# Two first products of the last experts issued inside the last feed-forward, with the second weights' low parts and the recurrence's last norm moved

## What was changed

- TensorE's transposes of sequence 0's coefficients move from ahead of the last feed-forward to ahead of its third product; the fourth layer's first products of steps 0 and 1 are issued ahead of its third and fourth products, and no longer after it.
- VectorE weighs step 0 ahead of the third layer's last adding (`add_ffn`).
- GpSimd takes the second weights' low parts ahead of adding sequence 6.
- The third layer's last norm moves into the first sequence of the fourth: its moments behind step 3 (VectorE), its power behind step 3 (GpSimd), its applying from step 3 to step 5 (ScalarE). The last adding stays at step 5 (GpSimd).

```diff
@@ fourth layer, gpsimd
                     r.split_x(pool, b + 1, 1 - p)
+                if first and i == 3:
+                    before.last_power(pool)
                 if first and i == 5:
                     before.last_add(pool)
@@ fourth layer, scalar
-                if first and i == 3:
+                if first and i == 5:
                     before.last_apply(act)
@@ fourth layer, tensor
+    EARLY = 2
+
+    def first_products(pe, i):
+        if i == 0:
+            pe.wait_ge(weights_loaded, weights_count)
+            pe.wait_ge(front.filled, 3)
+            pe.wait_ge(low_bits_done, 1)
+        first_product_of(pe, 0, 0, i, True)
...
             for i in range(STEPS):
-                first_product_of(b, p, i, first)
+                if not first or i >= EARLY:
+                    first_product_of(pe, b, p, i, first)
...
-        pe.wait_ge(weights_loaded, weights_count)
-        pe.wait_ge(front.filled, 3)
-        pe.wait_ge(low_bits_done, 1)
@@ fourth layer, vector (weigh is moved out of vector, else the same)
+    def first_weigh(dve):
+        weigh(dve, 0, 0, True)
...
             for i in range(STEPS):
-                weigh(b, i, first)
+                if not first or i >= 1:
+                    weigh(dve, b, i, first)
+                if first and i == 3:
+                    before.last_moments(dve)
@@ third layer, gpsimd
         for b in range(SEQS):
             body(b)
+        next_stage().second_low(pool)
         add(SEQS - 2)
-        next_stage().second_low(pool)
+
+    def last_power(pool):
         norm_3.take_power(pool, SEQS - 1)
@@ third layer, tensor
             for f in range(FCH + LAG):
                 if f < FCH:
                     if f >= 2:
+                        if b == SEQS - 1:
+                            if f == 2:
+                                r.move_parts(pe, 0)
+                            next_stage().first_products(pe, f - 2)
                         pe.wait_ge(relu_done, b * FCH + f - 1)
...
-            if after == 0:
-                r.move_parts(pe, 0)
             ffn(b)
@@ third layer, vector
             if after == 0:
                 r.choose(dve, 0)
+                next_stage().first_weigh(dve)
             add_ffn(b)
...
-        moments_3(SEQS - 1)
+
+    def last_moments(dve):
+        dve.wait_ge(out3_done, 2 * SEQS)
+        norm_3.take_moments(dve, SEQS - 1, lambda t: out3[(SEQS - 1) % 2][:, t, :])
```

More of the change, by code:

```diff
@@ L1483, in scalar, with first_product_of @@
         norm_out.apply(act, LAST, lambda t: yn[:, t, :], last_tile, tiles=FIRST_HALF)
-    def tensor(pe):
[L1486 to L1494, removed]
+    def first_product_of(pe, b, p, i, first):
+        if not first or i >= HIDDEN:
+            pe.wait_ge(weighed_done, b * STEPS + i + 1 - HIDDEN)
+        elif i == HIDDEN - 1:
+            pe.wait_ge(before.tanh_g_done, SEQS)
+        if i == 0:
+            pe.wait_ge(r.x_low_done, b + 1)
+        r.product(pe, b, p, hidden_bank[i % HIDDEN][:, :], high["w1"][:, i, :], low["w1"][:, i, :])\
+         .then_inc(first_product, 1)
+    EARLY = 2
+    def first_products(pe, i):
+        if i == 0:
+            pe.wait_ge(weights_loaded, weights_count)
+            pe.wait_ge(front.filled, 3)
+            pe.wait_ge(low_bits_done, 1)
+        first_product_of(pe, 0, 0, i, True)
+    def tensor(pe):
         def biases(b, p, first, second):
@@ L1578, in tensor, with weigh @@
         move_last_out()
-    def vector(dve):
[L1581 to L1596, removed]
+    def weigh(dve, b, i, first):
+        n, slot = b * STEPS + i, (b * GROUPS + (i - 1) // GROUP) % SLOTS
+        dve.wait_ge(first_product, n + 1)
+        if not first or i >= HIDDEN:
+            before = n - HIDDEN
+            dve.wait_ge((low_even_done, low_odd_done)[i % 2], before // 2 + 1)
+        u, z = weighed[:, i % HIDDEN, :], hidden_bank[i % HIDDEN][:, :]
+        if i == 0:
+            dve.tensor_scalar(u, z, w["b1"][:, 0:1], None, ALU.add).then_inc(weighed_done, 1)
+            return
+        if (i - 1) % GROUP == 0:
+            dve.wait_ge(front.slot_loaded[slot],
+                        front.slot_count + 16 * ((b * GROUPS + (i - 1) // GROUP) // SLOTS + 1))
+        dve.scalar_tensor_tensor(out=u, in0=z, scalar=w["b1"][:, i:i + 1],
+                                 in1=coef_slots[slot][:, (i - 1) % GROUP, :], op0=ALU.add, op1=ALU.mult)\
+           .then_inc(weighed_done, 1)
+    def first_weigh(dve):
+        weigh(dve, 0, 0, True)
+    def vector(dve):
         def out_tile(t):
@@ L1658, in second_low @@
         low_bits(pool, w2, high_2, low_2, high_bits_done, low_bits_done, before=1)
-    return stage(sync=sync, gpsimd=gpsimd, scalar=scalar, tensor=tensor, vector=vector, second_high=second_high,
+    return stage(first_products=first_products, first_weigh=first_weigh, sync=sync, gpsimd=gpsimd, scalar=scalar, tensor=tensor, vector=vector, second_high=second_high,
                  second_low=second_low)
@@ L2244, in next_stage @@
         return nexts[0]
-    return stage(sync=sync, gpsimd=gpsimd, scalar=scalar, tensor=tensor, vector=vector, nexts=nexts,
+    return stage(sync=sync, gpsimd=gpsimd, scalar=scalar, tensor=tensor, vector=vector, nexts=nexts, last_moments=last_moments, last_power=last_power,
                  last_add=last_add, last_apply=last_apply, tanh_g_done=tanh_g_done, out3_done=out3_done, x_added=x_added)
```

## The program it belongs to

```python
# third layer, its last part (a feed-forward gated by a sigmoid)
kf = jnp.square(jax.nn.relu(jnp.einsum('btc,fc->btf', xk2, Wk_ffn)))      # FFN = 512
kv = jnp.einsum('btf,cf->btc', kf, Wv_ffn)
x = x + jax.nn.sigmoid(jnp.einsum('btc,dc->btd', xr2, Wr_ffn)) * kv
...
# fourth layer: a shared expert and 15 routed ones (all computed, the best 3 weighed)
shared = jax.nn.relu(xt @ sW1 + sb1) @ sW2 + sb2
logits = xt @ router_W + router_b
probs = jax.nn.softmax(logits / T, axis=-1)
top_p, top_i = jax.lax.top_k(probs, K)                                    # K = 3
cw = jnp.zeros((n, E), dtype=probs.dtype)
cw = cw.at[jnp.arange(n)[:, None], top_i].set(top_p)
h = jax.nn.relu(jnp.einsum('nd,edh->neh', xt, eW1) + eb1)
ye = jnp.einsum('neh,ehd->ned', h, eW2) + eb2
routed = jnp.einsum('ned,ne->nd', ye, cw)
return shared + routed
...
x = x + _layernorm(_L1_attn_ref(_layernorm(x, axis=-1), ...), axis=-1)
x = x + _layernorm(_L1_ffn_ref(_layernorm(x, axis=-1), ...), axis=-1)
```

## Where the time went without the edit

| | |
|---|---|
| median of 3 runs | 852.6 us (851.83 to 853.53) |
| profiled execution: its time / its span | 849.89 us / 848.2 us |
| TensorE matmul busy | 699.9 us (83%) |
| VectorE busy | 674.8 us (80%) |
| ScalarE busy | 471.7 us (56%) |
| GpSimd busy | 460.6 us (54%) |
| granted TensorE clock, mean | 0.929 |
| chain that ended last, by engine | PE 34%, DVE 25%, POOL 13%, issue 11%, DMA 7%, ACT 7% |

### Its profile

The page is one execution under the profiler, slowest core; times in us unless marked ns, Lnnn a source line. Parts: engine busy times, 40 slices in busy tenths (PEclk is TensorE's granted clock), DMA queues, the critical chain, the costliest instruction groups (busy, mean ns, idle before and its releaser), DMA issues.

```text
span 848.2 us, 16110 instructions
## 1 busy us (share of the span) xinstructions
PE 699.9 (83%) x5728; PEld 522.5 (62%) x5728; DVE 674.8 (80%) x1807; ACT 471.7 (56%) x938; POOL 460.6 (54%) x485
## 2 busy tenths in 40 slices
PE   3878899879777788888848897887469999999996
PEld 1456677656656667777525565554457778777774
DVE  5547787866784797888788989998858998989876
ACT  4434655545455345444626667765366667776674
POOL 7524565545475366565654454553445565665554
PEclk9679999999997889999979989998789999999998
DMA  5423532382100112111100000000034345435350
GB/s 149 94 41 74 112 63 55 83 166 62 31 5 5 48 51 82 71 52 63 39 1 0 1 1 1 1 0 1 0 127 161 126 163 200 133 134 194 141 200 25
DMA packets 42288, 62.73 MB, mean 74 GB/s; under 512 B 8088, under 2 KB 33832, under 8 KB 39136
## 3 DMA queue, kind: packets, MB, share of 16 engines
q1 hardware_dynamic: 31088, 57.69, 23.0%
q10 hardware_dynamic: 11120, 4.03, 2.4%
HBM read 46.24 MB, written 2.47 MB: 57 GB/s over the span
## 4 chain that ended last, share of the span: by engine, by line
PE 34%; DVE 25%; POOL 13%; issue 11%; DMA 7%; ACT 7%; SPq 2%; ACTq 0%; POOLq 0%; DVEq 0%
DMA at_q_rows<-at_max_partsT 6%; PE bank L1511 6%; POOL re_weighed_low L1374 4%; PE bank L908 3%; PE bank L910 2%; PE bank L909 2%; PE bank L540 2%; DVE sw_gated L1206 2%; PE bank L2048 2%; PE bank L556 2%; PE bank L509 2%; PE bank L514 2%; SPq L256 2%; PE bank L489 2%; DVE sw_hidden L1216 2%
## 5 line engine op out<-in xcount | busy, mean ns | idle before, releaser
L297 POOL TENSOR_SCALAR_AFFINE_SELECT at_probs<-at_probs 128x512 f32<-128x512 f32 x128 | 81.1, 636 | 112.3 <-ACT at_probs L405 111.4
L649 DVE TENSOR_REDUCE at_neg_max<-bank 128x4 f32<-128x512 f32 x128 | 85.8, 685 | 59.7 <-PE bank L514 58.4
L1374 POOL TENSOR_TENSOR re_weighed_low<-re_weighed,re_weighed_high 128x512 fp32r<-128x512 f32 x63 | 85.0, 1349 | 84.0 <-ACT re_weighed_high L1440 73.9
L405 ACT ACTIVATE at_probs<-bank 128x512 f32<-128x512 f32 x128 | 75.9, 595 | 89.9 <-PE bank L540 87.9
L1594 DVE SCALAR_TENSOR_TENSOR re_weighed<-bank,b,re_coefs 128x512 f32<-128x512 f32 x120 | 87.7, 743 | 15.8 <-PE bank L910 13.4
L1440 ACT ACTIVATE re_weighed_high<-re_weighed 128x512 fp32r<-128x512 f32 x128 | 77.6, 627 | 18.9 <-DVE re_weighed L1594 9.0
L1435 ACT ACTIVATE re_weighed<-re_weighed 128x512 f32<-128x512 f32 x64 | 40.3, 629 | 46.7 <-DVE re_weighed L1594 46.7
L1057 POOL TENSOR_TENSOR sw_weighed<-sw_hidden,sw_coefs 128x512 f32<-128x512 f32 x32 | 41.2, 1287 | 45.0 <-DVE sw_hidden L1216 44.8
L540 PE MATMUL bank<-at_q_rows,at_k_rows 128*128 128x128 bf16 x512 | 51.0, 226 | 15.2 <-DMA at_q_rows<-at_max_partsT 13.2
L1370 DVE SCALAR_TENSOR_TENSOR re_weighed_low<-re_weighed,re_weighed_high 128x512 fp32r<-128x512 f32 x64 | 61.2, 956 | 0.0
L509 PE MATMUL bank<-at_mask,ident_bf 128*128 128x512 bf16 x128 | 51.9, 406 | 10.4 <-DVE at_neg_max L649 10.4
(11 more groups left out here) (314 smaller groups left out, 1973.5 us busy)
## 6 DMA issues: line engine op xcount, KB each, us to landing
re_coefs<-rer_coefs_kept SPq DMA_DIRECT2D x24, 1280.0 KB, 6.9
sw_coefs<-swr_coefs_kept SPq DMA_DIRECT2D x64, 128.0 KB, 2.9
at_q_rows<-at_q SPq DMA_DIRECT2D x42, 128.0 KB
at_k_rows<-at_k SPq DMA_DIRECT2D x42, 128.0 KB
w<-in_L_ffn_eW ACTq DMA_DIRECT2D x2, 960.0 KB
out<-x_tokens SPq DMA_DIRECT2D x7, 256.0 KB, 2.5
at_q_rows<-at_q SPq DMA_DIRECT2D x12, 64.0 KB
at_k_rows<-at_k SPq DMA_DIRECT2D x12, 64.0 KB
```

The source lines that it names most:

```text
L297: pool.affine_select(out=slot, in_=slot, compare_op=ALU.is_ge, fill=0.0, base=0, pattern=[[0, GROUP], [1, P]], channel_multiplier=-1)\
L405: act.activation(probs[:, n % PROBS, :], key_bank[u % 2][:, :], ACT.Exp, scale=SCALE)\
L649: dve.tensor_reduce(neg_max[:, t, g * GROUP:(g + 1) * GROUP], score_bank[u % 2][:, :].rearrange("p (j k) -> p j k", k=P), AX.X, ALU.max, n ...
L1374: low = engine.tensor_tensor(weighed_low[:, s, :], weighed[:, i % HIDDEN, :], weighed_high[:, s, :].bitcast(FP32), ALU.subtract)
```

## Timing with the edit

About level: a run takes 0.48% less time than it did.

The changed kernel takes 847.06 us (median of 13 runs, 845.92 to 850.82). Beside it the kernel before takes 851.83 us (13 runs); the ratio is 0.9952, with a 95% interval of 0.9934 to 0.9970. By the ratio that is about 4.1 us faster (2.6 to 5.6 by its interval).

The account below looks back on a forecast made before the run. No engine was taken as saturated; the order of each engine's program bounds the kernel. Terms of -4.5, -1 for TensorE's shorter idling and +1 for the norm gave about -4.5 us: 848.1 us, range 845.7 to 850.6.

Parts of the forecast that it names:

- A tiny VectorE instruction is held by GpSimd's subtraction: Before the first weighing: an instruction elsewhere under 0.2 us lasts 3.03 us, ending with GpSimd's 4.96 us subtraction of second weights.
- Step 1 is weighed about 4.5 us earlier: After the last feed-forward, still ending at about 621.4: weighing at about 623.5 to 624.5, if the coefficients have landed.
- TensorE's shorter idling, 1 us more: Ahead of step 2 of the fourth layer: TensorE idles less, a further gain of 1 us.
- The norm inside takes back 1 us: Moments, power and applying precede the last adding inside the experts; ScalarE waits for GpSimd's power, estimated to cost 1 us.
- Step 11 waits for the load behind the last adding, and the time follows it: Step 11's weighing waited 1.97 us for coefficients; last adding and step 11 come about 4 us earlier, later sequences keep pace.
- The way to the other side, an adding 2 us later than before: Norm's chain inside the experts holds ScalarE and GpSimd; last adding and step 11 2 us later, 854.6 us; slower 0.04.

## Afterwards

### Why the prediction came out, and where its sum was wrong

The main cause of the measured gain (ratio 0.9952, about 4.1 us): GpSimd's 4.96 us subtraction of the second weights' low parts no longer falls on the third layer's last norm, where it held VectorE up. With that part of the change alone the kernel took 847.58 us, a ratio of 0.9950. The stretch from the gate of the third layer's last sequence to the end of the program was then 236.3 us, against 240.3 before and 237.2 with the whole change. Two further parts work against each other: the first products issued inside the feed-forward gain 2.2 to 2.7 us of the stretch, and the norm moved inside the experts costs 3.1 to 3.6, each measured with and without the other. No run has these two without the moved subtraction. In what follows step n is expert n of the fourth layer's first sequence, and the last adding is GpSimd's adding of the third layer's last sequence to x.

- **A tiny VectorE instruction is held by GpSimd's subtraction: right.** An addition on 128x4 elements, 0.17 us in most places, lasted 3.03 us and ended at 628.04, with the subtraction at 628.02. With the subtraction about 10 us earlier it takes 0.17 us. It was not the only one held before: the same addition for the router's norm took 1.13 us and ended at 605.40, with a GpSimd instruction that ended at 605.38. VectorE's other instructions went on beside the subtraction: four moments from one tile took 0.87 us inside it before, and the weighing of step 0, which reads the accumulator bank, took 0.75 us inside it in the changed kernel. The Trainium skill, page "SBUF — State Buffer", section "Who interferes with whom", says that the two engines share a pair of ports as an exclusive lock, so that the later one blocks to the end of the other, and that an instruction with at most one SBUF input outside the two-port modes doesn't contend; these rows agree on both counts. The held addition has one SBUF input too, and no row shows the mode that it ran in. GpSimd's own power for that norm also stood behind the subtraction, but it was not what the rest waited for: it was ready at 629.49, and ScalarE, busy with high parts until then, applied it at 632.12 without idling.
- **Step 1 is weighed about 4.5 us earlier: right.** It came 16.27 us behind the gate and not 20.80, so 4.53 us earlier. The prediction let the feed-forward end where it did; it ended 0.55 us earlier (13.02 us behind the gate, 13.57 before). Its condition, that the coefficients have landed, was what held last: VectorE waited 1.20 us for them.
- **TensorE's shorter idling, 1 us more: too small in the traces.** The prediction put the gain before anything was given back at 5.5 us. With low parts and early products but the norm outside, the stretch from gate to end fell by 6.7 us (240.3 to 233.65); the measured time fell by a ratio of 0.9926, 6.3 us, with an interval that holds 5.5 too. What TensorE's return cost before can be read from VectorE's waits for first products: 2.1 us ahead of steps 3 and 4, none there in the changed kernel. The clock was part of it: before, TensorE came back from 6.4 us without a matmul at half clock (0.51 granted, 14 matmuls in 5.1 us); with the low parts moved alone it came back from 3.6 us at full clock (mean 0.68, 18 matmuls in 5.3 us).
- **The norm inside takes back 1 us: the mis-sized step.** In the traces it takes back 3.6 us (237.2 us from gate to end with it, 233.65 with the norm put back outside) or, with the early products undone, 3.1 us (239.45 and 236.3). The measured medians differ by 1.7 us in the first pair (847.06 and 845.34) and by 3.4 us in the second (851.0 and 847.58). The prediction saw that ScalarE would wait for GpSimd's power, but not that GpSimd then waits in its turn. Moments behind step 3, then GpSimd's power behind step 3's low part and a 1.73 us split; ScalarE idles 2.93 us for it and applies for 1.65 us; only then does it take the high part of step 5, for which GpSimd has waited 3.00 us; then that low part; then the adding.
- **Step 11 waits for the load behind the last adding, and the time follows it: right.** The third group of coefficients is loaded into a buffer that the adding frees, and step 11 is the first to use it. The adding was to come about 4 us earlier and came 3.1 us earlier (33.14 us behind the gate, 36.24 before). With nothing changed but the adding put ahead of step 5's low part the kernel took 845.43 us, and the stretch 2.7 us less than the changed kernel. In all six kernels that were profiled step 11 starts 6.0 us after that adding ends, and the end follows 197.8 to 198.4 us later.
- **The way to the other side, an adding 2 us later than before: it did not come**, but its mechanism, the norm's chain holding ScalarE and GpSimd, is the one that cost 3.1 to 3.6 us. With the early products taken back out, low parts and norm inside together left 239.45 us of 240.3 (851.0 us, ratio 0.9998): a tie.

So the total was near (4.5 us forecast, about 4.1 measured) with some luck: by the traces two terms were both too small, a gain of 6.7 us put at 5.5 and a loss of 3.6 put at 1.

### What to carry to other kernels

When the next stage's buffers lie over the last stage's tiles, find the last instruction that frees them, and rank every move by when that instruction ends: an engine's work that is moved away from the start of the stage may land in front of it. A change of three parts that gains half a per cent can hold one part that takes back much of what another gains, so each part is worth a run without it. A large elementwise instruction on GpSimd belongs where VectorE has nothing that it can hold up.

### What the runs showed of the hardware that was not expected

- A releaser named by the profile can be another than the one that was waited for: with the last adding moved from step 5 to step 3 the profile put step 11's wait down to a low part, although step 11 does not need that low part; the program's waits and the constant 6.0 us behind the adding point to the load.
- Of two gaps without matmuls the longer (6.4 us, in the kernel before) was followed by half clock from the first matmul on, the shorter (3.6 us, with the low parts moved alone) by full clock first and a fall to half only while TensorE was busy again, about 1 us later. Gaps of 2.0 to 2.6 us in the three kernels with the early products were followed by the same fall, about 1 us after TensorE's return (0.53 granted from 628.6 to 631.5 us in the changed kernel).
